# Half of x2 in the experts' rows: added in a tile's last operation, no longer stored and loaded on its own

## Chip, cores and metric

One Trainium2 chip, one of its cores. Its engines are TensorE (PE, with its weight loads listed as PEld), VectorE (DVE), ScalarE (ACT), GpSimd (POOL) and SyncE (SP, which here only issues transfers). The metric is the device time of one execution in microseconds (us), as the median of several runs; lower is better.

## What is computed

Sixty-four images of 196 patches and 32 text tokens, so 228 rows of 192 numbers each. Tokenising and attention come first; the part that matters here is the mixture of experts that follows. In short:

```python
h = concat([tokens(x), txt])               # 64 x 228 x 192
h = h + attention(layernorm(h))            # called h1 in the kernel
x2 = layernorm(h)                          # no weights
logits = gelu(x2 @ w1 + b1) @ w2 + b2
# softmax over 8 experts, the 2 largest, gates scaled to a sum of one
moe = sum over the 2 chosen e of gate_e * (gelu(x2 @ down_w[e] + down_b[e]) @ up_w[e])
out = h + layernorm(x2 + moe) * gamma + beta
```

## The kernel before, in words

One program with three stages, one after the other, each a block in which every engine runs its own instruction list; the order is written out by hand, and semaphores tie the lists together. A barrier stands between the stages.

**Attention** (`stage_attention`) handles one image in each step, with up to ten images in flight at different ages: `at[5]` is the image that came in five steps ago. Per step PE multiplies patches (line 647), queries and keys (629), scores for the row maxima (698), scores for the weights (722) and the weighted sum (742). Queries and keys are split on DVE (`low_qk`, line 977), stored to DRAM by SP (295, after a wait at 291) and loaded back (306 to 309) before PE can form the scores of the next image (698). At the end of an image DVE adds the residual (`residual`, line 1018), takes mean and variance (`h1_moments`, 1025 to 1029), and after POOL has made the inverse root (`root3`, lines 400 and 403) scales the rows into `x2p` (`x2_scale`, 1038). After `x2_scale` DVE goes to the next step: `bias` (915, for which PE's line 647 waits), then maxima (988), then `low_qk` (977). SP stores h1 (320, 321) and x2 (326, 328). The router works on `x2p`; POOL then sends every row of `x2p` to its two experts' regions of `xs_d` by indirect DMA (471). Such a row is 272 numbers wide: x2 with a repeated part (256), gates and slots (16).

**Experts** (`stage_experts`) walks over 64 tiles of 512 rows (four rows on each of 128 partitions). In step i PE transposes tile i+1 (`turn`, lines 1359 and 1360), multiplies down for tile i and up for tile i-1 (1365). DVE in step i multiplies the gates for tile i-2 (`gate`, 1494), splits tile i+1 (`low_x`, 1458 to 1460), picks gates and destinations of tile i+1 (`pick`, 1466 to 1478), and splits the hidden values of tile i (`low_hidden`, 1486). SP in step i loads tile i+2 (1275) into one of two buffers `xg`; it waits until tile i is transposed and picked. POOL sends the gated rows to `o_d` (1293).

**Combine** (`stage_combine`) takes 19 steps of 768 rows. Per step SP loads both experts' parts (1559), x2 (1562) and h1 (1565) into one of four buffers and stores the result (1573); DVE adds the two parts (1630), adds x2 (1633), takes statistics (1636, 1640) and adds h1 (1647); POOL makes the inverse root (1591 to 1597) and multiplies by gamma (1603); ACT scales (1620). The load of step j+4 is issued after the store of step j.

Of the kernel before, what the change touches and what calls it, by code (L numbers as in the profile page):

```python
# [23 lines left out]
ALU = mybir.AluOpType  # L24
# [8 lines left out]
P = 128  # L33
# [72 lines left out]
def stage_attention(nc, B, x_k, txt, w_center, w_halo, tok_b, tok_g, tok_beta, wqk, wv, wproj,  # L106
                    w1, b1, w2, b2, beta, tri_d, rank_d, token_d, ident_d, aug_d, h1_d, x2_d, xs_d, run):
    with ExitStack() as ctx:
# [6 lines left out]
        def sem(name):  # L115
            return ctx.enter_context(nc.semaphore(name))
# [100 lines left out]
        x2_out = [sem(f"x2_out{b}") for b in range(4)]  # L217
# [11 lines left out]
        def _(sp):  # L229
# [93 lines left out]
            def store_x2(im):  # L323
                subs = slice(2 * im.par, 2 * im.par + 2)
                sp.wait_ge(s["x2_ready"], im.n + 1)
                sp.dma_start(x2_d[im.n, 0:NP].rearrange("(t p) e -> p t e", p=PT), x2p[im.pair][0:PT, subs, 0:E]
                             ).then_inc(x2_out[im.pair], 16)
                sp.dma_start(x2_d[im.n, NP:N].rearrange("(t p) e -> p t e", p=TT), x2p[im.pair][PT:TOK, subs, 0:E]
                             ).then_inc(x2_out[im.pair], 16)
# [31 lines left out]
            for b in range(4):  # L361
                sp.wait_ge(x2_out[b], 32 * (B // 4))
                sp.wait_ge(sent[b], 16 * B)
# [5 lines left out]
        def _(pool):  # L369
# [134 lines left out]
        def _(act):  # L504
# [64 lines left out]
            def hidden_router(im):  # L569
                m = im.half  # L570
                act.wait_ge(s["w1_done"], m + 1)
                at_least(act, s["logits_done"], m)
                nc.scalar.activation(u[:, :], ps_oz[0:W1N, 0:PN], ACT.Gelu, bias=b1s[:, 0:1]).then_inc(s["u_ready"], 1)
# [306 lines left out]
        def _(dve):  # L880
# [140 lines left out]
            def h1_moments(im):  # L1021
                i = im.n
                dve.wait_ge(s["h1_ready"], i + 1)
                for t in range(2):
                    nc.vector.bn_stats(stats[:, 4 + t, :], h1[:, t, :]).then_inc(s["x2_once"], 1)
                dve.wait_ge(s["x2_once"], 3 * i + 2)
                nc.vector.memset(wait_pad[:, 0:1], 0.0)
                for t in range(2):
                    ins = nc.vector.bn_aggr(mv[:, 4 + t, :], stats[:, 4 + t, :])  # L1029
                ins.then_inc(s["stats3"], 1)  # L1030

            def x2_scale(im):
# [3 lines left out]
                at_least(dve, x2_out[k], 64 * im.eighth)  # L1036
# [145 lines left out]
def stage_experts(nc, B, run, xs_d, o_d, down_k, up_w, tables, ident_d):  # L1182
# [3 lines left out]
    with ExitStack() as ctx:  # L1186
# [29 lines left out]
        xg = [sb(f"xg{b}", [P, 4, ROW]) for b in range(2)]  # L1216
# [32 lines left out]
        x_in = [sem(f"f_x_in{b}") for b in range(2)]  # L1249
# [5 lines left out]
        def _(sp):  # L1255
# [13 lines left out]
            def load(t):  # L1269
                b = t.par  # L1270
# [42 lines left out]
        def _(act):  # L1313
# [11 lines left out]
            def hidden(t):  # L1325
# [3 lines left out]
                for m in range(2):  # L1329
                    act.wait_ge(s["down_done"], 2 * t.n + m + 1)  # L1330
                    nc.scalar.activation(z[b][:, m, :], ps_d[:, m, 0:TILE], ACT.Gelu, bias=wd_bias[t.quad][:, m:m + 1]
# [21 lines left out]
        def _(pe):  # L1353
            def turn(t):
                b = t.par
                pe.wait_ge(x_in[b], 16 * (t.half + 1))
# [51 lines left out]
        def _(dve):  # L1408
# [54 lines left out]
            def pick(t):  # L1463
                b, q, n = t.par, t.quad, 4 * t.n
                dve.wait_ge(x_in[b], 16 * (t.half + 1))
                tt(fields[:], xg[b][:, :, EW:ROW].rearrange("p a (c e) -> p a c e", c=2),
# [22 lines left out]
            def gate(t):  # L1489
# [21 lines left out]
def stage_combine(nc, B, o_d, x2_d, h1_d, gamma, out):  # L1511
# [4 lines left out]
    with ExitStack() as ctx:  # L1516
# [12 lines left out]
        x2 = [sb(f"cx2{b}", [P, K, E]) for b in range(DEEP)]  # L1529
        h1b = [sb(f"ch1b{b}", [P, K, E]) for b in range(DEEP)]  # L1530
        both = sb("both", [P, K, E])
# [11 lines left out]
        names = """consts const_in both_ready y_ready stats_chain moments root rstd_ready shift_chain shift_ready  # L1543
# [9 lines left out]
        def _(sp):  # L1553
            sp.dma_start(gam[:, :], gamma).then_inc(s["const_in"], 16)

            def load(j):
# [101 lines left out]
def early_fusion(nc, x_k, txt, w_center, w_halo, tok_b, tok_g, tok_beta, wqk, wv, wproj,  # L1658
# [4 lines left out]
    x2_d = nc.dram_tensor("x2_d", (B, N, E), F32, kind="Internal").ap()  # L1663
    xs_d = nc.dram_tensor("xs_d", (EXPERTS * region_rows(B), ROW), F32, kind="Internal").ap()
    o_d = nc.dram_tensor("o_d", (2 * B * N + TILE * tile_count(B), E), F32, kind="Internal").ap()
    with ExitStack() as ctx:
        run = ctx.enter_context(nc.sbuf_tensor("run", [P, SUBS, EXPERTS], F32))
        stage_attention(nc, B, x_k, txt, w_center, w_halo, tok_b, tok_g, tok_beta, wqk, wv, wproj,
                        w1, b1, w2, b2, beta, tri, rank, token, ident, aug_d, h1_d, x2_d, xs_d, run)
        stage_experts(nc, B, run, xs_d, o_d, down_k, up_w, tables, ident)  # L1670
    stage_combine(nc, B, o_d, x2_d.rearrange("b n e -> (b n) e"), h1_d.rearrange("b n e -> (b n) e"), gamma, out)
# [68 lines left out]
```

## Time and profile before

| | us |
|---|---|
| median of 3 runs (2485.54 to 2491.5) | 2490.52 |
| the profiled execution | 2476.74 |
| its span, first to last instruction | 2474.7 |
| attention, about | 0 to 1836 of the span |
| expert tables, first loads | 1836 to 1900 |
| expert tiles | 1900 to 2285 |
| combine | 2294 to 2475 |

Over the span PE is busy 78%, DVE 68%, POOL 47%, ACT 43% of the time. Such a share is an average over stages with different limits, so the stages are read apart: for each, what is never idle, and where nothing is, which wait ends last. Durations of single instructions and waits come from the profiled execution. A start time in a timeline is in us from the start of the span; "[0.60 <-X]" at its end says that the engine sat idle for that long before, and that X ended it.

### The profile page before, as it was taken

What the parts mean: (1) busy time and instruction counts of PE and PEld (TensorE: products, weight loads), DVE (VectorE), ACT (ScalarE), POOL (GpSimd) and SP (SyncE); (2) the same over time, 40 slices, a digit from 0 to 9 for tenths busy, and PEclk for the clock granted to TensorE, in tenths of its full rate; (3) what the DMA queues carried; (4) which work ended last, traced back from release to release, by engine and by line L of the source; (5) the groups of instructions that cost most, each with busy time, mean ns of one, the idle gap of its engine ahead of it and who ended that gap; (6) DMA issues with size and microseconds to landing.
All of it is one profiled execution on the core that took longest, in us unless ns stands there. A gap on an engine that the chain in (4) does not pass through costs nothing. (4 is left out here: it accounts for less than half of the span.)

```text
span 2474.7 us, 51930 instructions
## 1 busy us (share of the span) xinstructions
PE 1932.8 (78%) x16288; PEld 1609.9 (65%) x16289; DVE 1679.7 (68%) x4511; ACT 1052.6 (43%) x1724; POOL 1151.5 (47%) x2043
## 2 busy tenths in 40 slices
PE   2788988989898888889888898898842999998000
PEld 2667777777677677767767776776522999997000
DVE  2567777767676677767667776777523888886686
ACT  0134444444344344434434443444422766765223
POOL 1011444434444444434434443444462777777576
PEclk9899999999999999999999999999655999999555
DMA  4445555555455555545555454554215444443886
GB/s 142 130 121 144 144 151 157 139 146 154 127 151 145 140 140 149 147 132 136 157 138 143 134 157 129 146 155 118 74 46 189 163 167 156 168 160 130 330 319 262
DMA packets 190563, 379.49 MB, mean 153 GB/s; under 512 B 44256, under 2 KB 138080, under 8 KB 179680
## 3 DMA queue, kind: packets, MB, share of 16 engines
q1 hardware_dynamic: 153440, 319.19, 44.0%
q0 software_dynamic: 36864, 57.15, 7.4%
q8 instruction: 126, 2.06, 0.4%
q14 instruction: 133, 1.09, 0.2%
HBM read 235.36 MB, written 139.82 MB: 152 GB/s over the span
## 5 line engine op out<-in xcount | busy, mean ns | idle before, releaser
L647 PE MATMUL ps_tok<-w_tok,xk 128*98 128x192 f32 x3072 | 594.0, 338 | 77.5 <-DMA k_aug<-key_rows 44.6
L988 DVE TENSOR_REDUCE maxes<-ps_m 114x4 f32<-114x912 f32 x384 | 422.4, 1100 | 311.5 <-PE ps_m L698 307.8
L647 PEld LDWEIGHTS ps_tok<-w_tok,xk 128*98 128x98 f32 x3072 | 485.6, 169 | 123.8 <-issue 81.2
L547 ACT ACTIVATE probs<-ps_e 114x912 f32<-114x912 f32 x384 | 356.2, 928 | 366.7 <-PE ps_e L722 330.5
L471 POOL DMA_INDIRECT xs_d<-x2p,slot x256 | 293.6, 1147 | 72.3 <-issue 72.3
L1293 POOL DMA_INDIRECT o_d<-o_g,dest x256 | 258.2, 1008 | 88.1 <-issue 87.0
L698 PE MATMUL ps_m<-k_aug,q_aug 49*114 49x228 f32 x1536 | 154.1, 279 | 74.6 <-DMA k_aug<-aug_d 74.3
L400 POOL TENSOR_TENSOR var_eps<-mv,eps 114x2 f32<-114x2 f32 x64 | 12.5, 195 | 404.8 <-DVE mv L1029 404.8
L742 PE MATMUL ps_oy<-probs,v 114*32 114x228 f32 x3072 | 199.7, 380 | 1.2 <-DVE o_n L1007 0.6
L722 PE MATMUL ps_e<-q_aug,k_aug 50*114 50x228 f32 x1536 | 185.2, 320 | 17.4 <-issue 15.7
L722 PEld LDWEIGHTS ps_e<-q_aug,k_aug 50*114 50x114 f32 x1536 | 109.1, 179 | 102.0 <-issue 78.5
L698 PEld LDWEIGHTS ps_m<-k_aug,q_aug 49*114 49x114 f32 x1536 | 113.0, 181 | 87.3 <-issue 52.4
L555 ACT COPY o_t<-ps_oy 128x228 f32<-128x228 f32 x192 | 67.1, 349 | 225.3 <-PE ps_oy L742 224.7
L1365 PE MATMUL ps_u<-wu_h,z_l 128*128 x512 | 140.1, 274 | 0.0
L1365 PE MATMUL ps_u<-wu_l,z_h 128*128 x512 | 139.9, 273 | 0.0
L1365 PE MATMUL ps_u<-wu_h,z_h 128*128 x512 | 138.7, 271 | 0.1
L382 POOL TENSOR_TENSOR var_eps<-mv,eps 98x2 f32<-98x2 f32 x64 | 12.9, 201 | 256.3 <-DVE mv L926 255.7
L742 PEld LDWEIGHTS ps_oy<-probs,v 114*32 114x32 f32 x3072 | 83.3, 113 | 70.1 <-issue 39.5
L506 ACT CAST x_h<-ps_ox 128x456 fp32r<-128x456 f32 x128 | 68.6, 536 | 127.2 <-PE ps_ox L656 127.2
L1317 ACT CAST fx_h<-ps_x 128x1024 fp32r<-128x1024 f32 x64 | 65.0, 1015 | 122.0 <-PE ps_x L1360 122.0
L391 POOL TENSOR_TENSOR var_eps<-mv,eps 114x2 f32<-114x2 f32 x64 | 12.5, 196 | 221.5 <-DVE mv L949 221.5
L1359 PE MATMUL ps_x<-ident,xg 128*128 128x128 f32 x256 | 61.0, 278 | 66.6 <-DMA xg<-xs_d 63.7
(244 smaller groups left out, 4992.1 us busy)
## 6 DMA issues: line engine op xcount, KB each, us to landing
xk<-in_x_k SPq DMA_DIRECT2D x64, 1176.0 KB, 5.2
aug_d<-qk_c SPq DMA_DIRECT2D x256, 171.0 KB, 3.2
xg<-xs_d SPq DMA_DIRECT2D x64, 544.0 KB, 3.7
q_aug<-aug_d SPq DMA_DIRECT2D x128, 171.0 KB, 4.1
k_aug<-aug_d SPq DMA_DIRECT2D x128, 171.0 KB, 4.1
parts<-o_d SPq DMA_DIRECT2D x19, 1152.0 KB, 6.9
q_aug<-aug_d SPq DMA_DIRECT2D x128, 85.5 KB, 3.1
k_aug<-aug_d SPq DMA_DIRECT2D x128, 85.5 KB, 3.9
```

The source lines that it names most:

```text
L471: pool.indirect_dma_start(xs_d, bass.IndirectOffsetOnAxis(ap=slot[k][:, c, e:e + 1], axis=0), x2p[k][:, c, :], None).then_inc(sent[k], 16)
L506: nc.scalar.copy(dst, src).then_inc(s[sem_name], 1)
L547: nc.scalar.activation(probs[:, t, pp:pp + 2].rearrange("p a e n -> p e a n"), pair_scores(ps_e), ACT.Exp, scale=SCALE).then_inc(s["exp_do ...
L555: nc.scalar.copy(o_t[:, n], ps_oy[:, 0:N]).then_inc(s["ot_ready"], 1)
L647: mm = pe.matmul(ps_tok[0:PT, t * E:(t + 1) * E], xk[b][:, k, t * PT:(t + 1) * PT], w_tok[:, k, :], start=(k == 0), stop=(k == KC + KH - 1))
L698: mm = pe.matmul(ps_m[0:TOK, e, a * N:(a + 1) * N], q_aug[q][rows, pp + a, t * TOK:(t + 1) * TOK], k_aug[q][rows, pp + a, :], start=True, ...
L722: mm = pe.matmul(ps_e[0:TOK, e, a * N:(a + 1) * N], k_aug[q][rows, pp + a, t * TOK:(t + 1) * TOK], q_aug[q][rows, pp + a, :], start=True, ...
L742: mm = pe.matmul(ps_oy[32 * q:32 * q + 32, 0:N], v[b][:, k, 4 * n + q, :], probs[:, k, 2 * n + q // 2, q % 2, :], start=(k == 0), stop=(k ...
L988: nc.vector.tensor_reduce(maxes[im.par][:, t, :, pp:pp + 2], pair_scores(ps_m), AX.X, ALU.max).then_inc(s["max_read"], 1)
L1293: pool.indirect_dma_start(o_d, bass.IndirectOffsetOnAxis(ap=dest[t.quad][:, a:a + 1], axis=0), o_g[t.par][:, a, :], None).then_inc(o_out[t ...
L1317: nc.scalar.copy(x_h[t.par][:], ps_x[:, :, 0:TILE]).then_inc(s["xh_ready"], 1)
L1365: mm = pe.matmul(out_, a, c, start=(n == 0), stop=(n == len(lhs) - 1))
```

## The change

x2 is held as half its value. DVE forms 4 (variance + eps) in place of POOL's variance + eps, so that the inverse root is half as large, and the two places that use x2 in a nonlinear function scale by two. In the experts the gate operation becomes gate x result + x2 / 2, read from the tile's own `xg` rows; as each row goes to two experts, the sum of its two parts then holds x2 once. So `xg` must live until its tile is gated: it gets four buffers, and the load of a tile waits for the gating of the tile four before it. x2 is neither stored by attention nor loaded in combine, and one of combine's additions is gone.

```diff
-            def store_x2(im):
-                subs = slice(2 * im.par, 2 * im.par + 2)
-                sp.wait_ge(s["x2_ready"], im.n + 1)
-                sp.dma_start(x2_d[im.n, 0:NP]..., x2p[im.pair][0:PT, subs, 0:E]
-                             ).then_inc(x2_out[im.pair], 16)
...
                     store_h1(at[6])
-                    store_x2(at[6])
...
             def root3(im):
                 i = im.n
-                pool.wait_ge(s["stats3"], i + 1)
-                nc.gpsimd.tensor_tensor(var_eps[:, 4:6], mv[:, 4:6, 1], eps[0:TOK, 0:2], ALU.add
-                                        ).then_inc(s["moved"], 1)
                 pool.wait_ge(s["moved"], i + 1)
...
-                nc.scalar.activation(u[:, :], ps_oz[0:W1N, 0:PN], ACT.Gelu, bias=b1s[:, 0:1])...
+                nc.scalar.activation(u[:, :], ps_oz[0:W1N, 0:PN], ACT.Gelu, bias=b1s[:, 0:1], scale=2.0)...
...
                 ins.then_inc(s["stats3"], 1)
+                dve.wait_ge(s["stats3"], i + 1)
+                nc.vector.tensor_scalar(var_eps[:, 4:6], mv[:, 4:6, 1], 4.0, 4.0 * LN_EPS, ALU.mult, ALU.add
+                                        ).then_inc(s["moved"], 1)
...
-        xg = [sb(f"xg{b}", [P, 4, ROW]) for b in range(2)]
+        xg = [sb(f"xg{b}", [P, 4, ROW]) for b in range(4)]
...
-                free = t.n - 1
-                at_least(sp, s["turned"], free)
-                at_least(sp, s["picked"], free)
+                at_least(sp, s["gated"], t.n - 3)
...
-                for a in range(2):
-                    ins = tt(o_g[b][:, 2 * a:2 * a + 2, :],
-                             ps_u[:, 2 * b + a, 0:2 * E].rearrange("p (a e) -> p a e", a=2),
-                             field[t.quad][:, 2 * a:2 * a + 2, 0:1].broadcast_to([P, 2, E]), ALU.mult)
+                for a in range(4):
+                    ins = nc.vector.scalar_tensor_tensor(o_g[b][:, a, :], ps_u[:, 2 * b + a // 2, (a % 2) * E:(a % 2 + 1) * E],
+                                                         field[t.quad][:, a, 0:1], xg[t.quad][:, a, 0:E], ALU.mult, ALU.add)
...
-                sp.dma_start(x2[b][:].rearrange("p k e -> p (k e)"),
-                             x2_d[ROWS * j:ROWS * (j + 1), :].rearrange("(p r) e -> p (r e)", p=P)
-                             ).then_inc(in_sems[b], 16)
...
-                dve.wait_ge(in_sems[d], 48 * (j // DEEP + 1))
-                nc.vector.tensor_tensor(both[:], parts[d][:, :, 0], parts[d][:, :, 1], ALU.add).then_inc(s["both_ready"], 1)
-                dve.wait_ge(s["both_ready"], j + 1)
+                dve.wait_ge(in_sems[d], 32 * (j // DEEP + 1))
                 at_least(dve, s["scaled"], j - DEEP + 1)
-                nc.vector.tensor_tensor(y[b][:], both[:], x2[d][:], ALU.add).then_inc(s["y_ready"], 1)
+                nc.vector.tensor_tensor(y[b][:], parts[d][:, :, 0], parts[d][:, :, 1], ALU.add).then_inc(s["y_ready"], 1)
```

The Gelu of the experts' hidden values gets the same `scale=2.0`. Line numbers of the changed kernel are some 14 to 20 lower than those of the kernel before.

The order of instructions, at three places. First DVE in attention, from the residual of an image with an odd number to the first instruction of its second choice of expert; before:

```order
L1018 TENSOR_TENSOR h<-ps_oy,tok 114x384 [waits beta_added,proj_done]
L1025 BN_STATS stats<-h 114x6 [waits h1_ready]
L1025 BN_STATS stats<-h 114x6
L1027 MEMSET wait_pad 128x1 [waits x2_once]
L1029 BN_AGGR mv<-stats 114x2 x2
L988 TENSOR_REDUCE maxes<-ps_m 114x2x2 [waits max_scores]
L977 TENSOR_TENSOR qk_c<-ps_oz,qk_c 96x2x228 [waits qh_ready]
L1087 SCALAR_TENSOR_TENSOR r_6<-first,lg 114x32
```

and in the changed kernel:

```order
L1004 TENSOR_TENSOR h<-ps_oy,tok 114x384 [waits beta_added,proj_done]
L1011 BN_STATS stats<-h 114x6 [waits h1_ready]
L1011 BN_STATS stats<-h 114x6
L1013 MEMSET wait_pad 128x1 [waits x2_once]
L1015 BN_AGGR mv<-stats 114x2 x2
L1018 TENSOR_SCALAR var_eps<-mv 114x2 [waits stats3]
L974 TENSOR_REDUCE maxes<-ps_m 114x2x2 [waits max_scores]
L963 TENSOR_TENSOR qk_c<-ps_oz,qk_c 96x2x228 [waits qh_ready]
L1075 SCALAR_TENSOR_TENSOR r_6<-first,lg 114x32
```

One instruction, which waits for DVE's own aggregate, now stands ahead of the maxima and of everything that follows on DVE. Second, SP in the loop over expert tiles, one load (the row's address is read from `place_i`); before:

```order
L1271 ISA
L1271 TENSOR_LOAD place_i
L1271 ISA x2
L1275 ISA [waits f_picked,f_turned]
L1275 DMA xg<-xs_d 128x1088
```

and in the changed kernel:

```order
L1259 ISA
L1259 TENSOR_LOAD place_i
L1259 ISA x2
L1261 ISA [waits f_gated]
L1261 DMA xg<-xs_d 128x1088
```

The load keeps its place and waits for another event. DVE's list around that event, from the last split of the hidden values to the split of the next tile; before:

```order
L1486 TENSOR_TENSOR z_l<-z,z_h 128x512 [waits f_zh_ready]
L1494 TENSOR_TENSOR o_g<-ps_u,field 128x384 [waits f_o_out0,f_up_done]
L1494 TENSOR_TENSOR o_g<-ps_u,field 128x384
L1455 ISA
L1455 TENSOR_LOAD owner_i
L1455 ISA x2
L1456 REGISTER_ALU
L62 ISA [waits f_xh_ready]
L1458 TENSOR_TENSOR fx_l<-ps_x,fx_h 128x512 [waits f_down_done]
```

and in the changed kernel:

```order
L1472 TENSOR_TENSOR z_l<-z,z_h 128x512 [waits f_zh_ready]
L1480 SCALAR_TENSOR_TENSOR o_g<-ps_u,field,xg 128x192 [waits f_o_out0,f_up_done]
L1480 SCALAR_TENSOR_TENSOR o_g<-ps_u,field,xg 128x192 x3
L1441 ISA
L1441 TENSOR_LOAD owner_i
L1441 ISA x2
L1442 REGISTER_ALU
L62 ISA [waits f_xh_ready]
L1444 TENSOR_TENSOR fx_l<-ps_x,fx_h 128x512 [waits f_down_done]
```

Four instructions of 192 columns, which read `xg` too, take the place of two of 384. Third, DVE in combine, one step; before:

```order
L1630 TENSOR_TENSOR both<-parts 128x1152 [waits c_in0]
L1633 TENSOR_TENSOR y<-both,cx 128x1152 [waits c_scaled,c_both_ready]
L1636 BN_STATS cstats<-y 128x6 [waits c_y_ready]
L1636 BN_STATS cstats<-y 128x6 x5
L1638 MEMSET wait_pad 128x1 [waits c_stats_chain]
L1640 BN_AGGR cmv<-cstats 128x2 x6
L1647 TENSOR_TENSOR y_o<-y_g,ch1b 128x1152 [waits c_stored0,c_weighted]
```

and in the changed kernel:

```order
L1611 TENSOR_TENSOR y<-parts 128x1152 [waits c_scaled,c_in0]
L1614 BN_STATS cstats<-y 128x6 [waits c_y_ready]
L1614 BN_STATS cstats<-y 128x6 x5
L1616 MEMSET wait_pad 128x1 [waits c_stats_chain]
L1618 BN_AGGR cmv<-cstats 128x2 x6
L1625 TENSOR_TENSOR y_o<-y_g,ch1b 128x1152 [waits c_stored0,c_weighted]
```

One addition of 1152 columns is gone; the rest stands as it stood.

## Rows read from the trace of the kernel before

**Rows 1.** Windows, attention and expert tiles: span, busy per engine, clock, DMA share, GB/s.

```profile
0.00:1836.00 1836.00, 1555.54 (x13600) 1261.00 (x13601) 1225.81 (x3410) 733.49 (x1157) 730.68 (x1580) 0.95 0.51 137
...
1900.00:2285.00 385.00, 376.87 (x2688) 348.50 (x2686) 310.57 (x768) 260.40 (x449) 267.09 (x316) 0.99 0.45 155
```

**Rows 2.** Waits, attention, 300 to 1700 us (52 images): total us, times, longest.

```profile
DVE h L1018 <- PE ps_oy L629: 58.1, 52, 3.1
...
PE ps_m L698 <- DMA k_aug<-aug_d: 46.2, 46, 2.8
...
PE ps_tok L647 <- DVE h_pre L915: 30.4, 31, 2.8
```

**Rows 3.** Waits of SP's queue, the same stretch.

```profile
SPq L291 <- DVE qk_c L977: 241.5, 52, 9.8
```

**Rows 4.** Timeline of DVE, one step of attention: start, duration, line, operation.

```profile
1662.24 0.15 DVE L1029 BATCH_NORM_AGGREGATE mv<-stats 114x2 f32<-114x6 f32 x1
1662.30 1.07 DVE L988 TENSOR_REDUCE maxes<-ps_m 114x4 f32<-114x912 f32 x1
...
1667.30 0.60 DVE L977 TENSOR_TENSOR qk_c<-ps_ox,qk_c 96x456 fp32r<-96x456 f32 x1
```

**Rows 5.** Timeline, a DVE instruction that waits for the one before it, and its successor.

```profile
1904.86 0.17 DVE L1472 TENSOR_SCALAR empty<-field 128x4 f32<-128x4 f32 x1
...
1905.07 0.16 DVE L1474 TENSOR_TENSOR instead<-empty,table 128x4 f32<-128x4 f32 x1
```

**Rows 6.** Timeline, one expert tile: pick, load, gate, transposes of two tiles.

```profile
2090.63 0.17 DVE L1478 SCALAR_TENSOR_TENSOR dest<-field,instead 128x4 uint32<-128x4 f32 x1 [0.29 <-DMA o_d<-o_g,dest]
...
2091.04 11.76 SPq L1275 DMA_DIRECT2D xg<-xs_d  x3
...
2091.25 0.27 PE L1359 MATMUL ps_x<-ident,xg 128*128 128x128 f32 x1
...
2091.95 1.01 DVE L1494 TENSOR_TENSOR o_g<-ps_u,field 128x384 f32<-128x384 f32 x2
...
2097.08 0.27 PE L1359 MATMUL ps_x<-ident,xg 128*128 128x128 f32 x1
```

**Rows 7.** The line that loads a tile (1275), issue to landing, 64 loads.

```profile
DMA to landing us min/median/max: 3.2/3.7/4.1
```

**Rows 8.** Waits, expert tiles, 1930 to 2260 us: DVE's largest.

```profile
DVE fx_l L1458 <- PE ps_d L1365: 37.8, 56, 1.0
```

**Rows 9.** Timeline, attention: two DVE instructions of the new gate's kind, 192 columns.

```profile
1646.74 0.75 DVE L940 SCALAR_TENSOR_TENSOR tok<-h_gam,rstd,tokbeta 98x192 f32<-98x192 f32 x2
```

**Rows 10.** Chain that ended last, combine: start, us, engine and line.

```profile
2320.81 0.35 SPq L1573
...
2338.28 0.43 SPq L1559
2338.76 0.87 SPq L1562
2339.67 8.41 DMA ch1b<-h_d
...
2350.41 1.37 DVE y L1633
...
2444.34 0.34 SPq L1573
```

**Rows 11.** Windows, combine between the first and the last of those stores.

```profile
2321.00:2444.30 123.30, 0.00 (x0) 0.00 (x0) 96.76 (x224) 38.31 (x84) 88.40 (x70) 0.50 0.88 335
```

**Rows 12.** Timeline, combine: POOL and DVE at the same time, twice.

```profile
2373.59 1.32 POOL L1593 TENSOR_TENSOR crstd<-cvar,neg_half 128x6 f32<-128x6 f32 x1
...
2374.36 1.36 DVE L1630 TENSOR_TENSOR both<-parts 128x1152 f32<-128x1152 f32 x1 [0.91 <-DMA ch1b<-h_d]
...
2384.02 2.61 POOL L1603 TENSOR_TENSOR y_g<-y_n,gam 128x1152 f32<-128x1152 f32 x1
2384.04 3.81 DVE L1633 TENSOR_TENSOR y<-both,cx 128x1152 f32<-128x1152 f32 x1
```

More of the change, by code:

```diff
@@ L106, in stage_attention @@
 def stage_attention(nc, B, x_k, txt, w_center, w_halo, tok_b, tok_g, tok_beta, wqk, wv, wproj,
-                    w1, b1, w2, b2, beta, tri_d, rank_d, token_d, ident_d, aug_d, h1_d, x2_d, xs_d, run):
+                    w1, b1, w2, b2, beta, tri_d, rank_d, token_d, ident_d, aug_d, h1_d, xs_d, run):
     with ExitStack() as ctx:
@@ L216, in stage_attention @@
         h1_out = sem("h1_out")
-        x2_out = [sem(f"x2_out{b}") for b in range(4)]
         sent = [sem(f"sent{b}") for b in range(4)]
@@ L321, in store_h1 @@
                 sp.dma_start(h1_d[im.n, NP:N].rearrange("(t p) e -> p t e", p=TT), h1b[PT:TOK, :, :]).then_inc(h1_out, 16)
-            def store_x2(im):
-                subs = slice(2 * im.par, 2 * im.par + 2)
-                sp.wait_ge(s["x2_ready"], im.n + 1)
-                sp.dma_start(x2_d[im.n, 0:NP].rearrange("(t p) e -> p t e", p=PT), x2p[im.pair][0:PT, subs, 0:E]
-                             ).then_inc(x2_out[im.pair], 16)
-                sp.dma_start(x2_d[im.n, NP:N].rearrange("(t p) e -> p t e", p=TT), x2p[im.pair][PT:TOK, subs, 0:E]
-                             ).then_inc(x2_out[im.pair], 16)
             def step(at):
@@ L361, in _ @@
             for b in range(4):
-                sp.wait_ge(x2_out[b], 32 * (B // 4))
                 sp.wait_ge(sent[b], 16 * B)
@@ L572, in hidden_router @@
                 at_least(act, s["logits_done"], m)
-                nc.scalar.activation(u[:, :], ps_oz[0:W1N, 0:PN], ACT.Gelu, bias=b1s[:, 0:1]).then_inc(s["u_ready"], 1)
+                nc.scalar.activation(u[:, :], ps_oz[0:W1N, 0:PN], ACT.Gelu, bias=b1s[:, 0:1], scale=2.0).then_inc(s["u_ready"], 1)
             def exp_router(im):
@@ L1035, in x2_scale @@
                 at_least(dve, sent[k], 128 * im.eighth)
-                at_least(dve, x2_out[k], 64 * im.eighth)
                 for t in range(2):
@@ L1248, in stage_experts @@
         s = {n: sem("f_" + n) for n in names}
-        x_in = [sem(f"f_x_in{b}") for b in range(2)]
+        x_in = [sem(f"f_x_in{b}") for b in range(4)]
         o_out = [sem(f"f_o_out{b}") for b in range(2)]
@@ L1269, in load @@
             def load(t):
-                b = t.par
+                b = t.quad
                 row = sp.value_load(place_i[0:1, ds(t.n, 1)], min_val=0, max_val=EXPERTS * region_rows(B) - TILE)
-                free = t.n - 1
-                at_least(sp, s["turned"], free)
-                at_least(sp, s["picked"], free)
+                at_least(sp, s["gated"], t.n - 3)
                 sp.dma_start(xg[b][:].rearrange("p a e -> p (a e)"),
@@ L1330, in hidden @@
                     act.wait_ge(s["down_done"], 2 * t.n + m + 1)
-                    nc.scalar.activation(z[b][:, m, :], ps_d[:, m, 0:TILE], ACT.Gelu, bias=wd_bias[t.quad][:, m:m + 1]
+                    nc.scalar.activation(z[b][:, m, :], ps_d[:, m, 0:TILE], ACT.Gelu, bias=wd_bias[t.quad][:, m:m + 1], scale=2.0
                                          ).then_inc(s["z_ready"], 1)
@@ L1354, in turn @@
             def turn(t):
-                b = t.par
-                pe.wait_ge(x_in[b], 16 * (t.half + 1))
+                b = t.quad
+                pe.wait_ge(x_in[b], 16 * (t.quarter + 1))
                 at_least(pe, s["xl_ready"], t.n)
@@ L1464, in pick @@
                 b, q, n = t.par, t.quad, 4 * t.n
-                dve.wait_ge(x_in[b], 16 * (t.half + 1))
-                tt(fields[:], xg[b][:, :, EW:ROW].rearrange("p a (c e) -> p a c e", c=2),
+                dve.wait_ge(x_in[q], 16 * (t.quarter + 1))
+                tt(fields[:], xg[q][:, :, EW:ROW].rearrange("p a (c e) -> p a c e", c=2),
                    hot[:, ds(t.n, 1), :].unsqueeze(1).broadcast_to([P, 4, 2, EXPERTS]), ALU.mult
@@ L1508, in _, with stage_combine @@
             run_tiles(dve, NT, step)
-def stage_combine(nc, B, o_d, x2_d, h1_d, gamma, out):
+def stage_combine(nc, B, o_d, h1_d, gamma, out):
     K = 6 if B * N % (6 * P) == 0 else 3
@@ L1528, in stage_combine @@
         parts = [sb(f"parts{b}", [P, K, 2, E]) for b in range(DEEP)]
-        x2 = [sb(f"cx2{b}", [P, K, E]) for b in range(DEEP)]
         h1b = [sb(f"ch1b{b}", [P, K, E]) for b in range(DEEP)]
-        both = sb("both", [P, K, E])
         y = [sb(f"y{b}", [P, K, E]) for b in range(DEEP)]
@@ L1541, in stage_combine @@
         minus = sb("cminus", [P, K])
-        names = """consts const_in both_ready y_ready stats_chain moments root rstd_ready shift_chain shift_ready
+        names = """consts const_in y_ready stats_chain moments root rstd_ready shift_chain shift_ready
             scaled weighted out_ready""".split()
@@ L1662, in early_fusion @@
     h1_d = nc.dram_tensor("h1_d", (B, N, E), F32, kind="Internal").ap()
-    x2_d = nc.dram_tensor("x2_d", (B, N, E), F32, kind="Internal").ap()
     xs_d = nc.dram_tensor("xs_d", (EXPERTS * region_rows(B), ROW), F32, kind="Internal").ap()
@@ L1668, in early_fusion @@
         stage_attention(nc, B, x_k, txt, w_center, w_halo, tok_b, tok_g, tok_beta, wqk, wv, wproj,
-                        w1, b1, w2, b2, beta, tri, rank, token, ident, aug_d, h1_d, x2_d, xs_d, run)
+                        w1, b1, w2, b2, beta, tri, rank, token, ident, aug_d, h1_d, xs_d, run)
         stage_experts(nc, B, run, xs_d, o_d, down_k, up_w, tables, ident)
-    stage_combine(nc, B, o_d, x2_d.rearrange("b n e -> (b n) e"), h1_d.rearrange("b n e -> (b n) e"), gamma, out)
+    stage_combine(nc, B, o_d, h1_d.rearrange("b n e -> (b n) e"), gamma, out)
 def kernel(**inputs):
```

## The prediction, made before the changed kernel ran

> **What bounds the kernel now.** I read the windows first, to see what is never idle in each stage, then the waits of the stage that has idle time, then the chain of the last stage.
>
> In the expert tiles PE is busy 376.9 of 385 us [rows 1] and stands in no list of waits. Two successive tiles start 5.83 us apart [rows 6]; that is PE's own work, and what is taken from or given to another engine there shows only once it makes PE wait. In attention PE is busy 1555.5 of 1836 us [rows 1], so something else ends last. In 52 images it waits 46 times, 1.0 us each, for keys that come back from DRAM, and 31 times, 1.0 us each, for DVE's bias; DVE in turn waits for PE's projection before every residual, 52 times in 52 images [rows 2]. That is a closed loop through every image: projection, residual, DVE's list up to the split of queries and keys, store, load, scores, projection. SP sits idle 4.6 us per image until DVE's split is there [rows 3], so a transfer fewer ahead of it on SP's queue wins nothing. In combine PE does nothing; the chain goes store, load, landing, additions, store, and one turn of it carries two steps [rows 10].
>
> **Combine, the gain.** From 2320.81 to 2444.34 there are 7 turns, 14 of the 19 steps [rows 10]: 123.5 / 7 = 17.65 us a turn, 8.82 a step. A turn loses three things. The issue of the x2 load: 0.43 us by its neighbour, up to 0.87 by its own row [rows 10]; I take 0.43, since the longer one holds waiting in a full queue, which the next issue would inherit. Its transfer: 768 x 192 x 4 bytes is 0.59 MB; the DMA engines move 335 GB/s at a busy share of 0.88 [rows 11], so 381 GB/s while they work, and 0.59 MB is 1.55 us of the 8.41 us landing. One addition: 1.37 us [rows 10], less if it was hidden, more if it stalled. Together 3.35 us, a turn of 14.3 us, 7.15 us a step. The bytes say nearly the same: a step moves 4 x 0.59 MB instead of 5, and 2.36 MB at 335 GB/s is 7.04 us. So 7 x 3.35 = 23.5 us, and for filling and draining (five steps, one turn's saving each) 6.7 us: **30 us off**. Bounds: 36 us if the transfers run nearer to their 381 GB/s, 18 us by the third rival.
>
> **Attention, a new instruction in the loop.** What leaves: POOL's addition, and two SP issues and 0.17 MB per image. Nobody on the loop waits for these: SP is idle ahead of the next store anyway [rows 3], and the new order still needs POOL for the root. I price them at nothing; their cover is that idle time. What comes: DVE computes the variance term itself, after a wait for its own aggregate, and behind it on DVE are queued the next maxima, both splits, the scaling of x2 and the bias. Today the maxima start 0.06 us after the second aggregate starts, and from there to the split at 1667.30, eleven instructions on, DVE is not idle once [rows 4]. In the trace an instruction that waits for DVE's previous one starts 0.21 us after that one started [rows 5]; the aggregate is 0.15 us long and overlaps today. I take 0.22 us per image. Ends: 0 if a gap appears that I don't see, 0.27 if nothing overlaps. It goes round the loop whenever PE waits for the keys: 46 of 52 images [rows 2], so 64 x 46 / 52 x 0.22 = 12.5, **12 us on**, bounds 0 and 17. A gain is excluded: nothing on the loop gets shorter. The root itself is not late: POOL gives up as much as DVE takes, and x2's scaling moves back by the same amount.
>
> **Experts, the gate and the later load.** The gate is now two instructions of 384 columns, 1.01 us together [rows 6]. Four of 192 columns with two more operands: the nearest row has two of that kind in 0.75 us [rows 9], so four in 1.45 with one overlap more. Ends: 1.01 (same columns) and 2.02 (if half the width costs the same). DVE idles 37.8 / 56 = 0.67 us a tile ahead of its next split [rows 8], which hides the 0.44 more. POOL sends after the gate and nobody waits for it closely.
>
> The load is the tighter place. Today tile i+2's load follows the pick of tile i: that ends at 2090.80, the load goes out at 2091.04 [rows 6], 0.24 us later, and lands 3.7 us after [rows 7], 2.3 us before its transposes at 2097.08. In the changed kernel it follows the gate of tile i-2, which starts at 2091.95, right in front of which DVE has no idle time. From there to the transposes are 5.13 us. Needed: gate 1.45, reaction 0.24, landing 3.7, sum 5.39, so 0.26 too late. What PE loses is half of that per tile: the gate hangs on the tile multiplied two turns before, so that one late turn gives the next one air. 0.13 x 60 tiles = 8 us; some landings come before the median, I take **7 us on**. Bounds: 0 (gate 1.01, landing 3.2: 4.45 us, in time) and 37 (gate 2.02, landing 4.1: 6.36 us, 0.62 a tile).
>
> **Sum.** -30 + 12 + 7 = -11. On the profiled execution's 2476.74 us (2474.7 of span and 2 around it) that is 2465.7. The median of the runs, 2490.52, lies 14 us above that execution; the terms are differences, so the forecast goes on the median: **2479.5**.
>
> **Rivals.** *First, both costs hidden.* The 0.22 us falls into a gap, or the loads land in time. For it: the shortest landing is 3.2 us, and PE does not wait for the keys in 6 of 52 images. Against it: DVE's list without a gap [rows 4]. Then only combine counts: 2490.5 - 30 = 2460.5.
>
> *Second, the load bites, and the kernel gets slower.* The price is 60 tiles x half of what gate, 0.24 and landing exceed 5.13 us. It outweighs the other terms (30 - 12 = 18 us) from an excess of 0.60, so from gate plus landing of 5.49 us; at a gate of 1.45 that is a landing of 4.04, inside the range of [rows 7]. For it: loads now start together with POOL's sends of the same tile. Against it: in 64 loads the median is 3.7, with sends always under way. At its end, gate 2.02 and landing 4.1, it gives 2490.5 - 30 + 12 + 37 = 2509.5.
>
> *Third, combine hangs on DVE and POOL.* At 2384.04 DVE's addition takes 3.81 us instead of 1.36 while POOL multiplies by gamma for 2.61 [rows 12]: one of the two waits for the other. DVE is busy 96.76 / 14 = 6.91 us a step [rows 11]. Take off the addition, 1.36, and add such a stall of 2.45 in every step: 8.0 us a step, 14 x 0.82 + 6.7 = 18 us off instead of 30, and 2490.5 - 18 + 19 = 2491.5, no change. For it: POOL's multiplication stays, and steps closer together meet more often. Against it: DVE had 1.37 us more of such work a step and still waited for a landing.
>
> The Trainium skill, page "SBUF — State Buffer", section "SBUF: two separate sides", says that a DVE instruction with two SBUF inputs and a GpSimd instruction that reads SBUF exclude each other for the whole of an instruction. The addition against gamma agrees (3.81 us [rows 12]). The root does not: DVE's 1.36 us addition began 0.77 us into its 1.32 us and was not stretched [rows 12]. By that rule taken whole this third rival would be the forecast, so I give it somewhat more weight than its rows do.
>
> **How the numbers follow.** Forecast 0.48, first rival 0.17, second 0.14, third 0.17, mixtures 0.04. About 0.3%, 7.5 us, is what a measurement of this kernel can tell from no change, so faster means below 2483. The forecast's own range is 2470 to 2488 (combine 26 to 34, costs 12 to 26); four fifths of it lie below 2483, as all of the first rival does and little of the rest: faster 0.59. Slower, above 2498: most of the second rival and some mixtures, 0.14. Within: 0.27. The range reaches down to the first rival and up past the third, into the second: 2460 to 2502.
>
> **What would show it.** Right: combine's steps near 7.2 us, with the DMA share still near 0.88; attention longer by about 12 us, PE's waits per image up by 0.2 us; PE waiting for xg in many tiles by some tenths of a us, tiles 5.9 to 6.0 us apart; the four gate instructions in about 1.45 us. Wrong: attention as long as before (the loop had air), tiles at 5.83 us (the load is in time) or beyond 6.2 (second rival), combine's steps near 8 us with DVE additions of 3.8 us in most of them (third), or a stage that changes which the sum leaves alone, the 64 us of tables above all.

## The result, and the profile after

The kernel after takes 2470.6 us (median of 10 runs, 2458.1 to 2481.9) where the kernel before, run beside it, takes 2488.4: a ratio of 0.994, 95% interval 0.991 to 0.997, so 15 us less, between 8 and 22 (the medians themselves lie 17.8 apart). The forecast was 11 less. The two profiled executions have spans of 2474.7 and 2466.8 us. Cut at the first and last residual of attention, the first and last transposes of the expert tiles and the end, they differ by +6.2 in attention and the start (its residuals alone span 1662.3 and 1666.5), -0.8 in the tables, **+14.5 in the tiles and -27.8 from the last transposes to the end**. So the sum came close because one cost was forecast too high and another too low.

Windows of the kernel after, a stretch of each stage (span, busy time of PE, PEld, DVE, ACT and POOL, clock, DMA share, GB/s); the counterparts are [rows 1, 11]:

```profile
0.00:1836.00 1836.00, 1549.23 (x13588) 1257.30 (x13589) 1216.56 (x3461) 731.32 (x1156) 713.21 (x1504) 0.95 0.49 131
1905.00:2290.00 385.00, 372.75 (x2613) 341.30 (x2613) 320.82 (x876) 256.39 (x443) 263.39 (x302) 0.99 0.43 152
2320.00:2440.00 120.00, 0.00 (x0) 0.00 (x0) 86.41 (x253) 43.78 (x96) 95.03 (x82) 0.50 0.86 322
```

**Last part.** The DMA share is as before (0.86, was 0.88), DVE is less busy and POOL more. The chain that ended last (start, duration, engine and line) has, as its first, a turn of two steps of 14.70 us, from store to store; the mean turn of [rows 10] was 17.65:

```profile
2335.33 0.35 SPq L1553
...
2335.72 0.43 SPq L1542
...
2336.20 7.96 DMA ch1b<-h_d
...
2344.18 2.35 DVE y L1611
...
2350.03 0.34 SPq L1553
```

Of the 8.41 us landing 7.96 are left, and the whole issue and the whole addition of x2 are gone. Over 14 steps, counted as in [rows 10] from the first store to the fifteenth, it is 7.38 us a step in place of 8.82. Later turns of the chain look different; the experiments on the last part come back to them.

**Tiles.** Waits from 1945 to 2260 us (total, times, longest):

```profile
DVE fx_l L1444 <- PE ps_d L1351: 23.8, 37, 1.3
PEld ps_x L1345 <- issue: 9.3, 17, 1.0
DVE dest L1464 <- DMA o_d<-o_g,dest: 9.0, 14, 1.0
PE ps_x L1345 <- DMA xg<-xs_d: 6.3, 13, 0.8
```

PE, which had no wait here, now waits for xg. The third row is the one to look at: `dest`, the last operation of `pick`, writes a buffer that the sends of the tile four earlier must have left. Before, it waited 1.0 us in all over the same stretch. Before, every tile after the first few takes 5.83 us; now 39 of the 63 take 5.8 to 5.93 and 23, mostly every second one, up to 7.05; the average is 6.06.

**Attention.** DVE's timeline in one step, with the new instruction (L1018) between the second aggregate and the maxima; in [rows 4] the maxima start 0.06 us after the second aggregate starts, here 0.28:

```profile
1669.11 0.15 DVE L1015 BATCH_NORM_AGGREGATE mv<-stats 114x2 f32<-114x6 f32 x1
1669.29 0.17 DVE L1018 TENSOR_SCALAR var_eps<-mv 114x2 f32<-114x2 f32 x1
1669.39 1.11 DVE L974 TENSOR_REDUCE maxes<-ps_m 114x4 f32<-114x912 f32 x1
```

The 0.22 us is there to the digit. PE's waits for the keys, which the forecast expected to grow by 0.2 us an image, do so between these two profiles (with weight loads 51.1 us before, 61.4 after), while DVE waits for PE's projection as before (300 to 1700 us; the counterparts are [rows 2]):

```profile
DVE h L1004 <- PE ps_oy L615: 59.4, 52, 3.1
PE ps_m L684 <- DMA k_aug<-aug_d: 53.7, 47, 2.7
```

Whether the loop pays the 0.22 us is the question for the experiments.

### The profile page after: what moved, and what is told of

Read it like the earlier page. It is cut to its first block and busy times, and to the rows that moved or that the text cites. A ratio compares the mean times of both kernels' runs of the same rounds, so it can differ in the third digit from the quotient of the medians.

```text
span 2466.8 us, 51722 instructions
## 1 busy us (share of the span) xinstructions
PE 1934.6 (78%) x16288; PEld 1610.4 (65%) x16289; DVE 1661.7 (67%) x4684; ACT 1051.6 (43%) x1724; POOL 1140.9 (46%) x1979
## 5 line engine op out<-in xcount | busy, mean ns | idle before, releaser
L1279 POOL DMA_INDIRECT o_d<-o_g,dest x256 | 265.9, 1039 | 84.0 <-issue 83.5
L389 POOL TENSOR_TENSOR rstd<-var_eps,neg_half 114x2 f32<-114x2 f32 x64 | 45.6, 712 | 424.4 <-DVE var_eps L1018 424.4
L380 POOL TENSOR_TENSOR var_eps<-mv,eps 114x2 f32<-114x2 f32 x64 | 12.5, 196 | 221.2 <-DVE mv L935 221.2
```

What stands on the lines that cost most here:

```text
L1279: pool.indirect_dma_start(o_d, bass.IndirectOffsetOnAxis(ap=dest[t.quad][:, a:a + 1], axis=0), o_g[t.par][:, a, :], None).then_inc(o_out[t ...
```

## The experiments

The table holds what the profile of each kernel gives, in us: first to last residual of attention, period of a tile (first to last transposes, over 63), last transposes to the end, and a step of the last part (first to fifteenth store, over 14). "b" marks kernels built from the one before.

```
                            attention   a tile   last part   a step
before                  b     1662.3     5.83      207.8      8.82
after                         1666.5     6.06      180.0      7.38
e1_xg8                        1665.4     6.03      187.3      7.64
e2_root_on_pool               1681.7     6.16      180.9      7.46
e3_no_gamma                   1665.6     6.09      171.6      7.08
e4_no_gamma_before      b     1681.8     5.82      200.1      8.50
e5_dest8                      1695.9     5.95      182.0      7.47
e6_xg8_dest8                  1686.4     5.83      182.6      7.67
e7_four_gates_before    b     1683.5     5.83      210.4      8.92
e8_root_on_dve_before   b     1679.7     5.83      210.5      8.90
e9_xg8_early_load             1679.3     5.83      183.5      7.69
e10_late_load_before    b     1679.8     5.95      208.4      8.85
e11_third_load_back           1675.5     6.11      198.7      8.16
e12_second_addition_back      1676.3     6.13      201.3      8.46
```

The tile column repeats well for the same code. The step column repeats to 0.3 us (7.38 to 7.69 for one code), and another stretch of 14 steps moves it by as much. The attention column does not repeat, also because the runs come from several chips, so times of whole kernels are compared only where many runs were taken.

### The tiles: which wait costs the time

**Eight buffers for xg.**

```diff
-        xg = [sb(f"xg{b}", [P, 4, ROW]) for b in range(4)]
+        xg = [sb(f"xg{b}", [P, 4, ROW]) for b in range(8)]
...
-                at_least(sp, s["gated"], t.n - 3)
+                at_least(sp, s["gated"], t.n - 7)
```

> The changed kernel with eight buffers for the tiles' rows, so that a load waits for the gating of the tile eight before it, which is long done. Theory (the later load costs): the tiles' period, 6.05 us on average in the changed kernel, returns to the 5.83 us of the kernel before, PE's waits for xg vanish, and some 14 us of the total go. Rival (the longer gate on DVE costs, or the sends behind it): the four gate instructions stay, so the period stays near 6.05 us and the total does not move.

The load now runs up to seven tiles ahead, and PE no longer waits for xg in the stretch. The tiles stay at 6.03 us, and the time at 0.995 of before (0.993 to 0.997). Its largest DMA wait, same stretch as above:

```profile
DVE dest L1465 <- DMA o_d<-o_g,dest: 41.9, 25, 2.1
```

So the late landing of xg, the forecast's own reason, is not enough: with it gone, the wait for the sends takes its place.

**Eight buffers for dest, then both.**

```diff
-        dest = [sb(f"dest{b}", [P, 4], U32) for b in range(4)]
+        dest = [sb(f"dest{b}", [P, 4], U32) for b in range(8)]
...
-                at_least(dve, o_out[b], 64 * (t.half - 1))
+                at_least(dve, o_out[b], 64 * (t.half - 3))
```

> The kernel after with one thing changed: dest, the rows to which a tile is sent, has eight buffers in place of four, so that the last operation of pick waits for the landing of the sends of eight tiles back in place of four (2.3 us for 17 of 22 such waits counted in the stretch of the tiles of the kernel after, at L1464). xg keeps its four buffers. Theory of the dest wait: the gate's sum is 0.4 us longer, so sends start and land later, and this wait on VectorE is what takes the tiles from 5.83 to 6.06 us each; without it 5.83 to 5.90, the tiles' stretch 367 to 372 us in place of 382, the whole some 10 us under the kernel after. Theory of the load (the rows of a tile are fetched later): the waits of TensorE for xg stay, 1 us each in every fourth tile or more, and the period stays at 6.0 to 6.1.

> The kernel after with eight buffers for xg and eight for dest. If the load and the wait for dest each keep the tiles at 6.03 to 6.06 us as soon as the other is gone, both together bring 5.83 to 5.88: 367 to 370 us of tiles, a time of 2455 to 2461 in place of 2470. If neither is the cause but the longer list of VectorE (four operations of 0.41 us where two took 1.0 us together), the period stays at 6.0 and the time at 2468 to 2472.

With dest alone the wait for the sends is gone, PE's waits for xg stay, and a tile takes 5.95, between the two theories (the 22 waits of 2.3 us in that expectation are, in the trace, 18 in the whole stage and 14 in the stretch above). With both it takes 5.83, every tile after the first few, and the time is 0.989 of before (0.985 to 0.992). Each of the two waits holds the tiles when the other is taken away: the late load alone costs 7.7 us in the 63 tiles (e5), the sends alone 12.5 (e1), both together 14.5, in one profile each.

**The longer gate alone.** The kernel before with four operations in the gate, as after, adding zeros.

```diff
-                for a in range(2):
-                    ins = tt(o_g[b][:, 2 * a:2 * a + 2, :],
...
+                for a in range(4):
+                    ins = nc.vector.scalar_tensor_tensor(o_g[b][:, a, :], ps_u[:, ...],
+                                                         field[t.quad][:, a, 0:1], zero_e[:, :], ALU.mult, ALU.add)
```

> The kernel before with the gate written as in the kernel after, four operations that multiply and add, except that what they add is a tile of zeros that stays in SBUF, so nothing else moves: xg keeps two buffers and its early load, attention stores x2 and the last part loads it. If the longer gate alone, with the sends behind it, ends the tiles, they take 6.0 to 6.1 us each (378 to 384 us of tiles, total some 12 to 15 us over the kernel before). If the later load is needed, 5.83 to 5.88 (367 to 370 us).

The gate takes 1.38 us here too, and the tiles stay at 5.83. DVE's slack shrinks and no more:

```profile
DVE fx_l L1460 <- PE ps_d L1366: 19.5, 51, 0.5
DVE dest L1480 <- DMA o_d<-o_g,dest: 2.0, 3, 1.1
```

0.38 us a tile are left of the 0.67 [rows 8]. The longer gate costs nothing by itself.

**When the load is issued.** e1 and this kernel differ in one line: what releases the load.

```diff
-                at_least(sp, s["gated"], t.n - 7)
+                at_least(sp, s["picked"], t.n - 1)
```

> The kernel after with eight buffers for xg, and with the load of a tile released by pick (of the tile two ahead of it in the list), as in the kernel before, in place of by the gate; dest keeps its four buffers and the gate its four operations. Theory: what hurts is when the load is issued. Released by the gate it starts with the sends of the same step and shares the DMA engines with them, so the sends land 3.2 to 3.7 us after the last one left GpSimd's list in place of 2.4 or less, and pick's last operation waits for that. Issued as before, the waits for dest and for xg both vanish: 5.83 us a tile, 367 us of tiles, ratio to before 0.986 to 0.990. Rival: the sends land late because they start later behind a longer gate; then this kernel is as the one with eight xg buffers and the gate's release, 6.0 us a tile, 0.992 to 0.996.

5.83 us a tile with dest still in four buffers, and 2460.7 us (0.988 of before, 0.983 to 0.993), 24 us under the kernel before on that chip by the medians. The wait for the sends, in the same stretch:

```profile
DVE dest L1465 <- DMA o_d<-o_g,dest: 2.3, 6, 0.8
```

From 41.9 us to 2.3 by the moment at which a load goes out whose data nobody is waiting for. What happens there is seen in the timelines (start, duration, engine, line). First after, a tile in which `dest` waits; the send at 2100.06 is the last of its tile:

```profile
2097.56 1.38 DVE L1480 SCALAR_TENSOR_TENSOR o_g<-ps_u,field,xg 128x192 f32<-128x192 f32 x4
2099.11 12.86 SPq L1261 DMA_DIRECT2D xg<-xs_d  x3
2100.06 0.98 POOL L1279 DMA_INDIRECT o_d<-o_g,dest  x1 [0.30 <-issue]
...
2103.53 0.16 DVE L1464 SCALAR_TENSOR_TENSOR dest<-field,instead 128x4 uint32<-128x4 f32 x1 [0.85 <-DMA o_d<-o_g,dest]
```

Then e9, where the send at 2105.29 is the last:

```profile
2101.79 12.35 SPq L1262 DMA_DIRECT2D xg<-xs_d  x3
2102.79 1.39 DVE L1481 SCALAR_TENSOR_TENSOR o_g<-ps_u,field,xg 128x192 f32<-128x192 f32 x4
2105.29 0.96 POOL L1280 DMA_INDIRECT o_d<-o_g,dest  x1 [0.30 <-issue]
2107.61 0.16 DVE L1465 SCALAR_TENSOR_TENSOR dest<-field,instead 128x4 uint32<-128x4 f32 x1 [0.30 <-DMA o_d<-o_g,dest]
```

In e9 the load starts ahead of the gate, and with the 3.8 us that such a load takes there it is down at about 2105.6; the last send leaves POOL at 2106.25 and has landed 1.36 us later. After, the load starts at 2099.11, between a tile's last two sends; the last leaves at 2101.04, with the load (3.5 us) in flight, and lands 2.49 us later. That is the mildest of the 14 such waits in the stretch; the other 13 show 3.3 to 3.7 us, and in each of them the load had gone out 0.6 us before the last send's end. In e1 the last four waits of the stage, when no load goes out any more, show 1.44 to 1.45 us. With the old release DVE reaches `dest` without any wait within 2.85 us of the last send's end in 27 tiles of the stretch in e7 and in 21 in e9; in the kernel after in 2, in e1 in 1. Late landings are rarer with the old release, not gone: two waits in e7 and three in e9 show 3.2 to 3.7 us. POOL has no room to send earlier: its four sends and the operation ahead of them, 5.5 us from one such operation to the next where it doesn't wait (2106.27 to 2111.78 in e9), fill most of 5.83.

The Trainium skill, page "DMA: Bandwidth & Descriptors", section "Queues, rings and completion order", says that each DMA engine goes round the queues that have work, a packet from each in turn, so that SP's 544 KB and POOL's sends share the same engines. These traces agree as far as landings can show it (1.36 us alone, 2.49 and more beside a load); whether the two hold each other up in the engines or at the memory no run here separates.

**The late release alone, in the kernel before.** From the fifth tile on:

```diff
-                at_least(sp, s["turned"], free)
-                at_least(sp, s["picked"], free)
+                at_least(sp, s["gated"], t.n - 3)
```

> The kernel before with one thing changed: from the fifth tile on, the load into xg is released by the gate of the tile four before it, as in the kernel after; two buffers, the short gate without an addition, and x2 stored and loaded as before. Theory of the late load: 5.95 to 6.1 us a tile (375 to 384 us), with waits for xg on TensorE and for dest on VectorE, though the gate is the old one. Rival, that it takes the longer gate as well: 5.83 to 5.88.

With the old gate and nothing added, the release by the gate makes it 5.95 us a tile, 7.7 us in all, with 12.5 us of waits for dest and 2.7 for xg. That is half of the 14.5; as e7 shows no loss for the longer gate alone, the other half comes only where the longer gate and the late release meet. Some 5 of the 7.7 us lie in six tiles of 6.4 to 7.0 us, so this is one profile's sum and no steady price. Why it is about every second tile that is late in the kernel after, no run settles.

### Attention: is the 0.22 us paid

**DVE's operation alone, in the kernel before.**

```diff
-                nc.gpsimd.tensor_tensor(var_eps[:, 4:6], mv[:, 4:6, 1], eps[0:TOK, 0:2], ALU.add
-                                        ).then_inc(s["moved"], 1)
...
+                dve.wait_ge(s["stats3"], i + 1)
+                nc.vector.tensor_scalar(var_eps[:, 4:6], mv[:, 4:6, 1], 1.0, LN_EPS, ALU.mult, ALU.add
+                                        ).then_inc(s["moved"], 1)
```

> The kernel before with one part of the change alone: in attention the variance plus epsilon of the third normalization is made by VectorE, one operation after its aggregate, and GpSimd's addition is gone; x2 is scaled as before and still stored. The forecast's step said that the 0.22 us of this operation for 64 images lies on the loop that sets the pace: 52/46 to 64 of them, +10 to +17 us, thus 2498 to 2505. The rival: the loop has room there, or GpSimd's shorter list gives it back: 2486 to 2491.

0.9992 of before (0.9966 to 1.0019): 2 us less, between 9 less and 5 more. The +10 to +17 lie outside. (The kernel before took 2502.7 us on that chip, so it is the ratio that counts, not the times in the expectation.)

**The operation taken off DVE again, in the kernel after**; POOL does the addition, the root and the halving.

```diff
+                nc.gpsimd.tensor_tensor(var_eps[:, 4:6], mv[:, 4:6, 1], eps[0:TOK, 0:2], ALU.add
...
+                nc.gpsimd.tensor_tensor(rstd[:, 4:6], rstd_f[:, :], pos_half[0:TOK, :], ALU.mult
...
-                nc.vector.tensor_scalar(var_eps[:, 4:6], mv[:, 4:6, 1], 4.0, 4.0 * LN_EPS, ALU.mult, ALU.add
```

> The changed kernel with the variance term back on POOL, which adds eps, takes the root and halves it in one instruction more; DVE's list in attention is then as long as before, and x2 is still not stored. Theory (the added DVE instruction lies on the loop through every image and something else gave part of its cost back): attention from the first to the last residual, 1666.5 us in the changed kernel and 1662.3 before, falls by 10 to 14 us, below the kernel before. Rival (the loop has air, the 0.22 us per image costs little): it falls by 4 us or less.

1.0006 of before (0.9978 to 1.0034), so no faster than the kernel after at 0.994 but by the ratios some 16 us slower; neither the theory nor its rival had attention grow. Giving DVE its 0.22 us back this way wins nothing. POOL's list grows by two operations at the same time, so e8 is the cleaner test; where POOL's two further operations cost, this run doesn't show, since its attention (1681.7) lies inside the spread of the column.

The attention column says the same from another side. Unchanged attention of before: 1662.3, 1681.8, 1683.5, 1679.8 (before, e4, e7, e10), mean 1676.9. That of after, in eight kernels that don't touch it (after, e1, e3, e5, e6, e9, e11, e12): 1665.4 to 1695.9, mean 1676.4. These are means over several chips, so they exclude a large price and not a small one. The forecast's own sign, PE's longer wait for the keys (51.1 and 61.4 us above), decides nothing either: it is 62.2 in e7 and 59.0 in e10, whose attention is that of before. What leaving out the stores of x2 gives there was not tried by itself.

### The last part: transfers or DVE and POOL

**POOL's multiplication by gamma left out** (all but one column), in the kernel after and in the one before; both leave gamma out of the result.

```diff
-                nc.gpsimd.tensor_tensor(y_g[b][:], y_n[b][:], gam[:].unsqueeze(1).broadcast_to([P, K, E]),
+                nc.gpsimd.tensor_tensor(y_g[b][:, 0, 0:1], y_n[b][:, 0, 0:1], gam[:, 0:1],
```

> The changed kernel without the multiplication by gamma in combine (POOL multiplies one column only, the result is that without gamma). Theory (after the change POOL's chain ends combine's steps): the mean step, 7.4 us, falls to 6.5 to 7.0 us, where the transfers end it. Rival (the transfers end it already): it stays at 7.2 us or more.

> The kernel before, with the multiplication by gamma left out in the same way. If the loop of store, load and addition ended its steps and POOL did not, the mean step stays near 8.8 us less the stall that POOL puts on DVE's additions (0.6 us a step at most), so 8.2 to 8.8. If POOL's work already counted there, it falls below 8.2 us.

0.30 us a step in after (7.38 to 7.08), 0.32 in before (8.82 to 8.50); against the means of the kernels with the same last part, 7.55 and 8.87, it is 0.47 and 0.37. The 7.08 lies between the theory and its rival, the 8.50 inside 8.2 to 8.8. Taking away 2.6 us of POOL's list gives a fifth of it at most, so POOL alone does not set the pace.

It has come onto the chain, though. Before, the chain of these 14 steps holds no operation of POOL; after, POOL has 31% of it (12 to 25% in the five other kernels with this last part), and five landings stand on it where seven stood before. Four steps of the kernel after, from the store at 2350.03 to the one at 2379.41, hang on one landing:

```profile
2350.88 8.00 DMA ch1b<-h_d
2358.90 3.60 DVE y L1611
...
2364.80 1.23 POOL cvar L1571
2366.10 1.33 POOL crstd L1573
...
2368.55 2.58 POOL y_g L1583
2371.36 2.35 POOL crstd L1573
2374.25 3.75 POOL y_g L1583
2378.02 1.37 DVE y_o L1625
```

Without gamma (e3) the chain runs through the landings alone again. So after the change two paths lie close to each other, the landings and POOL's list, and shortening POOL's alone gives little.

**The removed load, and the removed addition, put back one at a time** in the kernel after, as dead work (h1 a second time; a sum that nobody reads).

```diff
+                sp.dma_start(x2[b][:].rearrange("p k e -> p (k e)"),
+                             h1_d[ROWS * j:ROWS * (j + 1), :].rearrange("(p r) e -> p (r e)", p=P)
+                             ).then_inc(in_sems[b], 16)
```

> The kernel after, with a third load in each step of the last part put back, of the size of the removed load of x2 (it reads h1 a second time, into buffers that nobody reads); VectorE keeps its single addition. If transfers set the pace of the last part before, a step takes 8.6 to 9.0 us (8.95 before, 7.45 to 7.70 in the kernels with the change). If the removed addition on VectorE was what paid, 7.4 to 7.8.

```diff
+                nc.vector.tensor_tensor(both[:], parts[d][:, :, 0], h1b[d][:], ALU.add).then_inc(s["both_ready"], 1)
+                dve.wait_ge(s["both_ready"], j + 1)
```

> The kernel after, with a second addition of the same size put back on VectorE in each step of the last part, ahead of the first (its result is read by nobody); no third load. If transfers set the pace: 7.4 to 7.9 us a step. If VectorE's list and its collisions with GpSimd set it: 8.4 to 9.0.

8.16 us a step with the load back, between the two theories, and 8.46 with the addition back, inside the range for DVE's list (the 8.95 and 7.45 to 7.70 of the first expectation are of another count of the steps). Six kernels with the last part of after (after, e1, e2, e5, e6, e9) have a mean step of 7.55; the load adds 0.61, the addition 0.91, together 1.52, and the kernels with both take 8.82 to 8.92, 1.3 more. Over the whole last part the load adds 16 us, the addition 19, and both together 27. So both removals count, and neither theory holds alone, but they do not simply add up: each put back alone costs more than its share of the two. Windows of 120 us, e11 and then e12:

```profile
2350.00:2470.00 120.00, 0.00 (x0) 0.00 (x0) 77.11 (x211) 41.05 (x90) 86.41 (x74) 0.50 0.93 354
```
```profile
2350.00:2470.00 120.00, 0.00 (x0) 0.00 (x0) 99.15 (x223) 41.05 (x90) 93.01 (x74) 0.50 0.76 273
```

With the load back the DMA engines are busier than ever (0.93); with the addition back they idle more (0.76) and DVE is at 99 of 120. The forecast added the two up as a landing and then DVE's list on one chain; the runs bear that out in part.

## Why the forecast came out, step by step

- **Combine, -30: right in size, split otherwise.** -27.8 on the two profiles. The turn was forecast at 14.3 us and is 14.77 in the mean of seven. The load's and the addition's share measured apart are 1.2 and 1.8 us per turn of two steps, against 1.98 and 1.37 in the forecast. The term of the transfer was too large: the landing of h1, in the mean of all loads of the 14 steps, goes from 8.66 us in the four kernels with the last part of before to 8.07 in the six, 0.6 us less and not 1.55. The term of the issue was too small: 0.87 us went, not 0.43. The third rival, DVE and POOL in each other's way, would have been 8.0 us a step. Its stall is there, but small: DVE's addition takes 1.9 to 2.2 us in the mean where it takes 1.36 alone, 0.5 to 0.8 us a step in place of 2.45.
- **Attention, +12: wrong.** The size of the operation was right to the digit, its price not: "It goes round the loop whenever PE waits for the keys". e8 puts the whole part at -2 (-9 to +5). DVE's list has no gap from the aggregate to the split in the one image of [rows 4], and that was taken for a proof that the delay goes round. DVE waits 52 times for PE's projection, though, about as long as before (59.4 us, was 58.1 [rows 2]). So either the time is given back somewhere that these rows don't show, or POOL's missing addition pays for it; which, stays open.
- **Experts, +7: the load's term right, another term missing.** +14.5 in all. The gate's 1.45 us was 1.38 to 1.39; the release 0.24 was 0.17 (the gate ended at 2098.94, the load went out at 2099.11); landing 3.5 us in the median. The load is as late as the sum said, and PE waits for it: in e5, where nothing else holds the tiles, this costs 7.7 us. The step that failed is the sentence "POOL sends after the gate and nobody waits for it closely": `dest` waits for the landing of the sends, and a load released by the gate goes out among them. The second rival named this meeting ("loads now start together with POOL's sends of the same tile") and then set it aside by the landing of the load, which hardly changed (3.5 us in the median, up to 5.5, against 3.7 and 4.1 [rows 7]); it is the landing of the sends that did. e9 and e10 show it from both sides.
- **The sum.** -30 + 12 + 7 = -11 against -28 in the last part, +14.5 in the tiles and about 0 in attention, -13 or so, and -15 (-22 to -8) in the timed runs. Two errors of opposite sign, 12 too much and 7 too little, lie inside the agreement, so that 11 came so near to 15 is in part luck.

The loss was not a price of the idea. With eight buffers and the old release (e9) the kernel stands at 0.988 of before, with eight buffers for xg and for dest (e6) at 0.989, against 0.994 for the change as made. The intervals of these ratios overlap a little; it is the 5.83 us a tile that shows it.

## What to carry to other kernels

When a buffer has to live longer, give it more buffers and keep the moment at which its load is released; here a release that moved next to another queue's transfers delayed those, and then whoever waited for them, even where the load itself was early. Price a new wait by asking which other landings its transfer will share the engines with. An engine without a gap in its list for a few microseconds isn't yet an engine that sets the pace: try the added instruction alone, in the kernel before.

## What the runs showed of the hardware

The landing of an indirect send, counted from the end of its instruction on POOL, ran from 1.36 us with no load in flight to 3.3 to 3.7 us in most of the tiles where DVE had to wait for it with a load just issued. Attention, with identical code, took from 1662 to 1684 us in four executions on several chips, and the tiles 5.83 us in each that had no wait, so one execution can tell a fifth of a microsecond per tile but not 10 us in attention. And POOL's root of six columns, 1.32 us in [rows 12], takes 2.3 us where DVE's addition began first, in the kernel before (2.34 at 2326.32) and in the kernel after:

```profile
2349.91 1.35 DVE L1611 TENSOR_TENSOR y<-parts 128x1152 f32<-128x1152 f32 x1
```
```profile
2350.13 2.32 POOL L1573 TENSOR_TENSOR crstd<-cvar,neg_half 128x6 f32<-128x6 f32 x1
```

There it is POOL that is held up; in [rows 12] POOL's root began first and DVE was not held. With gamma in place of the root DVE is held too: the addition at 2358.90 began 0.25 us into a multiplication of 2.62 us and took 3.6.
